# Depthwise taps of the query/key stage: tile 0 as band matrices on TensorE over regrouped rows, tiles 1 and 2 wholly on VectorE

### What does this kernel compute?

```python
qkv = conv1x1(gn(x), w_qkv) + b_qkv            # 192 -> 576 channels
qkv = depthwise_conv3x3(qkv, w_dw) + b_dw      # SAME, nine taps per channel
q, k, v = split(qkv)
q, k = normalised over all pixels, by head     # needs the sum of squares of each channel
attn = softmax(q k^T * temperature)            # the gram matrix, summed over all 65536 pixels
out = (attn v) w_out + b_out;  x = x + out
# second layer: x + scans over rows, columns and diagonals of gn(x)
```

### Which lines change?

Tile 0: the 10 rows of `y` of 12 channels are copied by DMA onto 120 partitions (one row on each), for two chunks side by side (2 x 256 columns), in 11 groups. One product with a band matrix of 121 x 96 makes the three vertical taps of 12 channels x 8 rows; three of them, shifted by one column each, make all nine, and a row of ones adds the bias. ScalarE evicts each group into one of three `rows_out`, and two DMAs bring it back into `acc` of the two chunks. This happens once per two chunks, after the jobs of the even one. Tiles 1 and 2: ScalarE makes the first tap, VectorE the other eight of each; the products of ScalarE and the adding DMAs are gone. The sum of q^T k stays in one PSUM bank over all chunks of an image, and is copied once; a third bank serves the transposes. The squares are made in halves, one after each job.

```diff
-def build(nc, xc, w_qkv, w_out, a_mat, g_mat, vec128, vec96, vec_scan, select, dup_d, mask_d, x1_d, part_d, out, H, W):
+BAND_CH = 12
+BAND_IN = R + 2
...
+QK_DVE_TILES = (1, 1, 2) + (1, 2) * 6 + (2,)
 
 
 def qk_dve_order():
...
-    mine = {0: ALL_TAPS[len(QK_PE_TAPS):], 1: ALL_TAPS[1 + len(QK_DMA_TAPS[1]):], 2: ALL_TAPS[1 + len(QK_DMA_TAPS[2]):]}
-    ops = [(0, tap) for tap in mine[0]] + [(j, tap) for pair in zip(mine[1], mine[2]) for j, tap in zip((1, 2), pair)]
+    ops = [(j, ALL_TAPS[1 + QK_DVE_TILES[:n].count(j)]) for n, j in enumerate(QK_DVE_TILES)]
     return [(j, tap, max((m for m in range(n) if ops[m][0] == j), default=None)) for n, (j, tap) in enumerate(ops)]
...
-    NADD = 2
+    NT = 3
+    NG = len(BANDS)
+    NO = 3
...
-        prod = {j: sb(ctx, f"prod{j}", [128, NPX]) for j in (1, 2)}
-        diag = sb(ctx, "diag", [128, len(QK_PE_TAPS), 128])
+        band_w = sb(ctx, "band_w", [128, NG * 3, BAND_CH * R])
+        rows_in = sb(ctx, "rows_in", [128, NG, 2, W + 2])
+        rows_out = [sb(ctx, f"rows_out{s}", [128, 2, W]) for s in range(NO)]
         qk_t = [sb(ctx, f"qk_t{s}", [128, 384]) for s in range(4)]
-        junk = sb(ctx, "junk", [128, NPX], BF16)
...
-        t_ps = [pb(ctx, f"t_ps{s}", [128, PSUM_BANK]) for s in range(2)]
-        gram_ps = [pb(ctx, f"gram_ps{s}", [128, PSUM_BANK]) for s in range(2)]
+        t_ps = [pb(ctx, f"t_ps{s}", [128, PSUM_BANK]) for s in range(NT)]
+        gram_ps = pb(ctx, "gram_ps", [128, PSUM_BANK])
...
+                def edge_rows(c):
+                    if c > 1:
+                        sp.wait_ge(s_rows, 16 * NG * (c - 1))
+                    sp.dma_start(y[c % 2][0][:, 0:2, :], y[(c - 1) % 2][0][:, R:R + 2, :]).then_inc(s_edge0, 16)
+                    if c > 1:
+                        sp.wait_ge(s_dw, NDW * (c - 1))
+                    for j in (1, 2):
+                        sp.dma_start(y[c % 2][j][:, 0:2, :], y[(c - 1) % 2][j][:, R:R + 2, :]).then_inc(s_edge[c % 2], 16)
+                def regroup_in(c):
+                    sp.wait_ge(s_yev, 3 + JOBS * c + 2)
+                    if c > 0:
+                        sp.wait_ge(s_edge0, 16 * c)
+                    else:
+                        sp.wait_ge(s_top, 4)
+                    if c % 2 == 0 and c > 0:
+                        sp.wait_ge(s_tap, NG * (c // 2))
+                    if c == NCH - 1:
+                        sp.wait_ge(s_bottom, 1)
+                    for g, (c0, n) in enumerate(BANDS):
+                        sp.dma_start(rows_in[0:BAND_IN * n, g, c % 2, :], y[c % 2][0][c0:c0 + n, :, :]).then_inc(s_rows, 16)
+                def regroup_out(m):
+                    if m > 0:
+                        sp.wait_ge(s_t, PT * 2 * m)
+                        sp.wait_ge(s_sq, 6 * 2 * m)
+                    for g, (c0, n) in enumerate(BANDS):
+                        sp.wait_ge(s_tev, NG * m + g + 1)
+                        for k in range(2):
+                            sp.dma_start(acc[k][0][c0:c0 + n, :], rows_out[(NG * m + g) % NO][0:R * n, k, :]).then_inc(
+                                s_out0[(NG * m + g) % NO], 16)
...
                 load(0)
+                sp.dma_start(band_w[:, :, :], band_d).then_inc(s_band, 16)
                 load(1)
+                regroup_in(0)
                 for c in range(NCH):
                     if c + 1 < NCH:
                         sp.wait_ge(s_yev, 3 + JOBS * (c + 1))
-                        if c > 0:
-                            sp.wait_ge(s_dw, NDW * c)
-                        for j in range(3):
-                            sp.dma_start(y[(c + 1) % 2][j][:, 0:2, :], y[c % 2][j][:, R:R + 2, :]).then_inc(s_edge[(c + 1) % 2], 16)
+                        edge_rows(c + 1)
                     if c + 2 < NCH:
                         load(c + 2)
+                    if c + 1 < NCH:
+                        regroup_in(c + 1)
+                        if c % 2 == 0:
+                            regroup_out(c // 2)
                 for s in range(2):
...
-                for c in range(NCH):
-                    for i in range(NADD):
-                        for j in (1, 2):
-                            if i == 0:
-                                pool.wait_ge(s_acc, 2 * c + j)
-                            pool.wait_ge(s_prod, 2 * NADD * c + 2 * i + j)
-                            pool.dma_start(acc[c % 2][j][:, :], prod[j][:, :], accum_op=ALU.add).then_inc(s_added[j], 16)
+                nc.gpsimd.memset(rows_in[:, :, :], 1.0).then_inc(s_top, 1)
+                pool.wait_ge(s_yev, 3 + JOBS * (NCH - 1) + 2)
+                nc.gpsimd.memset(y[1][0][:, R + 1, :], 0.0).then_inc(s_bottom, 1)
                 pool.wait_ge(s_yev, 3 + JOBS * NCH)
-                for j in range(3):
+                for j in (1, 2):
                     nc.gpsimd.memset(y[1][j][:, R + 1, :], 0.0).then_inc(s_bottom, 1)
-                for j in (1, 2):
-                    pool.wait_ge(s_added[j], 16 * NADD * NCH)
...
-                        pe.wait_ge(s_qkt, PT * c + t - 1)
+                    n = PT * c + t
+                    if n >= NT:
+                        pe.wait_ge(s_qkt, n - NT + 1)
                     for j in range(3):
-                        ins = nc.tensor.transpose(t_ps[t % 2][:, 128 * j:128 * j + 128], acc[c % 2][j][:, 128 * t:128 * t + 128], ident)
+                        ins = nc.tensor.transpose(t_ps[n % NT][:, 128 * j:128 * j + 128], acc[c % 2][j][:, 128 * t:128 * t + 128], ident)
...
-                                               stop=(t == PT - 1 and hp == 1), skip_group_check=True)
+                        ins = nc.tensor.matmul(gram_ps[0:KC, KC * hp:KC * hp + KC], qk_t[t % 4][:, KC * hp:KC * hp + KC],
+                                               qk_t[t % 4][:, C + KC * hp:C + KC * hp + KC], start=(c == 0 and t == 0 and hp == 0),
+                                               stop=(c == NCH - 1 and t == PT - 1 and hp == 1), skip_group_check=True)
...
-                def taps(c):
-                    if c > 0:
-                        pe.wait_ge(s_edge[c % 2], 48 * ((c + 1) // 2))
-                    else:
-                        pe.wait_ge(s_top, 3)
-                    pe.wait_ge(s_yev, 3 + JOBS * c + 2)
-                    for q in range(UNITS):
-                        if UNITS * c + q >= 2:
-                            pe.wait_ge(s_tev, UNITS * c + q - 1)
-                        for n, tap in enumerate(QK_PE_TAPS):
-                            ins = nc.tensor.matmul(tap_ps[q % 2][:, :], diag[:, n, :], shifted(c, 0, tap, q * UR, UR),
-                                                   start=(n == 0), stop=(n == len(QK_PE_TAPS) - 1))
+                def band_products(m):
+                    pe.wait_ge(s_rows, 16 * NG * (2 * m + 2))
+                    for g, (c0, n) in enumerate(BANDS):
+                        if NG * m + g >= 2:
+                            pe.wait_ge(s_tev, NG * m + g - 1)
+                        for dx in range(3):
+                            ins = nc.tensor.matmul(tap_ps[(NG * m + g) % 2][0:R * n, :], band_w[0:BAND_IN * n + 1, 3 * g + dx, 0:R * n],
+                                                   rows_in[0:BAND_IN * n + 1, g, :, dx:dx + W], start=(dx == 0), stop=(dx == 2))
                         ins.then_inc(s_tap, 1)
...
-                pe.wait_ge(s_diag, len(QK_PE_TAPS))
-                taps(0)
+                pe.wait_ge(s_band, 16)
...
-                                if c > 2:
-                                    pe.wait_ge(s_gadd, c - 1)
+                                for s in range(NO):
+                                    pe.wait_ge(s_out0[s], 32 * out_uses(s, (c + 1) // 2))
...
                     if nxt:
-                        taps(c + 1)
+                        if c % 2 == 0:
+                            band_products(c // 2)
...
                 def start_acc(c, j):
+                    if c > 0:
+                        act.wait_ge(s_edge[c % 2], 32 * ((c + 1) // 2))
+                    else:
+                        act.wait_ge(s_top, 3)
+                    if c >= 2:
+                        act.wait_ge(s_t, PT * (c - 1))
+                        act.wait_ge(s_sq, 6 * (c - 2) + 4)
+                    act.wait_ge(s_yev, 3 + JOBS * (c + 1))
                     nc.scalar.activation(acc[c % 2][j][:, :].rearrange("p (r w) -> p r w", w=W), shifted(c, j, ALL_TAPS[0], 0, R),
...
-                def evict_taps(c, q):
-                    act.wait_ge(s_tap, UNITS * c + q + 1)
-                    nc.scalar.activation(acc[c % 2][0][:, q * 512:(q + 1) * 512], tap_ps[q % 2][:, :], ACT.Identity,
-                                         bias=v128[:, 0, VEC_BDW:VEC_BDW + 1]).then_inc(s_tev, 1)
-                def product(c, i, j):
-                    before = NADD * c + i
-                    if before > 0:
-                        act.wait_ge(s_added[j], 16 * before)
-                    tap = QK_DMA_TAPS[j][i]
```

(147 more changed lines are left out.)

6 lines of the change are left out of this document (1 added, 5 removed).

### Where does the old version spend its time?

The page is one execution under the profiler, slowest core; times in us unless marked ns, Lnnn a source line. Parts: engine busy times, 40 slices in busy tenths (PEclk is TensorE's granted clock), DMA queues, the critical chain, the costliest instruction groups (busy, mean ns, idle before and its releaser), DMA issues. The chain is left out here.

```text
span 7094.8 us, 69046 instructions
## 1 busy us (share of the span) xinstructions
PE 6168.1 (87%) x27814; PEld 3177.5 (45%) x27814; DVE 5761.3 (81%) x4623; ACT 4025.2 (57%) x4279; POOL 348.2 (5%) x671
## 2 busy tenths in 40 slices
PE   0388888889679888898869999999995999979998
PEld 0245555555445555555534444444442444434444
DVE  8577878777758787777769999999995888867776
ACT  0166666666546666666636665666665777722221
POOL 0000000000000000000000000000000111100000
PEclk9999999999899999999989999999997999989999
DMA  9556555565355655656524555545545999979997
GB/s 414 216 117 148 120 141 138 123 146 120 84 129 121 141 128 132 142 121 146 114 95 160 178 170 185 171 168 180 176 160 151 242 259 260 253 282 391 384 382 320
DMA packets 765807, 1331.54 MB, mean 188 GB/s; under 512 B 21328, under 2 KB 612144, under 8 KB 693808
## 3 DMA queue, kind: packets, MB, share of 16 engines
q1 hardware_dynamic: 728624, 1058.69, 43.9%
q0 software_dynamic: 36864, 268.45, 18.6%
HBM read 707.49 MB, written 301.99 MB: 142 GB/s over the span
## 5 line engine op out<-in xcount | busy, mean ns | idle before, releaser
L550 DVE SCALAR_TENSOR_TENSOR acc<-y,v,acc 128x2048 f32<-128x2048 f32 x1088 | 2495.4, 2347 | 764.3 <-DMA acc<-prod 629.7
L927 DVE SCALAR_TENSOR_TENSOR acc<-y,v,acc 128x2048 f32<-128x2048 f32 x672 | 1530.8, 2347 | 32.1 <-ACT acc L839 32.1
L455 ACT ACTIVATE y<-y_ps,bias_y 128x1024 f32<-128x1024 f32 x384 | 428.6, 1116 | 844.4 <-PE y_ps L385 725.8
L414 PE MATMUL tap_ps<-y,diag 128*128 128x512 f32 x2048 | 891.6, 593 | 0.0
L393 PE MATMUL t_ps<-ident,acc 128*128 128x128 f32 x3072 | 534.0, 287 | 390.2 <-ACT qk_t L462 258.2
L379 PE MATMUL y_ps<-x_hi,wq_hi 128*128 128x512 f32 x1536 | 784.5, 636 | 46.5 <-ACT y L455 45.1
L414 PEld LDWEIGHTS tap_ps<-y,diag 128*128 128x128 f32 x2048 | 382.3, 189 | 462.4 <-issue 462.4
L393 PEld LDWEIGHTS t_ps<-ident,acc 128*128 128x128 f32 x3072 | 331.6, 142 | 556.3 <-ACT qk_t L462 314.6
L462 ACT ACTIVATE qk_t<-t_ps 128x384 f32<-128x384 f32 x1024 | 458.2, 488 | 136.7 <-PE t_ps L393 75.4
L1254 ACT ACTIVATE w_x<-w_x,u_add,u_mul 128x2048 f32<-128x2048 f32 x96 | 192.4, 2084 | 591.9 <-DMA w_x<-x_d 591.9
L1062 ACT ACTIVATE h_u<-h_x,u_add,u_mul 128x1024 f32<-128x1024 f32 x192 | 417.7, 2241 | 183.8 <-DVE h_h L1156 162.3
(11 more groups left out here) (193 smaller groups left out, 7749.3 us busy)
## 6 DMA issues: line engine op xcount, KB each, us to landing
acc<-prod POOLq DMA_DIRECT2D x256, 1024.0 KB, 8.8
x_half<-xc SPq DMA_DIRECT2D x64, 1536.0 KB, 10.3
res<-xc SPq DMA_DIRECT2D x64, 1536.0 KB, 10.2
x_d<-xb SPq DMA_DIRECT2D x96, 1024.0 KB, 8.5
h_x<-x_d SPq DMA_DIRECT2D x96, 1024.0 KB, 9.1
part_d<-h_x SPq DMA_DIRECT2D x96, 1024.0 KB, 8.5
w_x<-x_d SPq DMA_DIRECT2D x48, 2048.0 KB, 17.0
w_p<-part_d SPq DMA_DIRECT2D x48, 2048.0 KB, 13.0
```

Of the source, the lines that this page charges most:

```text
L414: ins = nc.tensor.matmul(tap_ps[q % 2][:, :], diag[:, n, :], shifted(c, 0, tap, q * UR, UR), start=(n == 0), stop=(n == len(QK_PE_TAPS) - 1))
L455: nc.scalar.activation(at, y_ps[:, :, :].rearrange("p h (r w) -> p h r w", w=W), ACT.Identity, bias=bias_y[:, j, b:b + 1]).then_inc(s_yev, 1)
L550: nc.vector.scalar_tensor_tensor(a, shifted(c, j, tap, 0, R), weight(j, tap), a, ALU.mult, ALU.add).then_inc(s_dw, 1)
L927: nc.vector.scalar_tensor_tensor(a, y[s][j][:, dy:dy + R, dx:dx + W], v128[:, 3 if j < 2 else 4, tap:tap + 1], a, ALU.mult, ALU.add).then_ ...
```

### How fast was the old version?

| | |
|---|---|
| time, median of three runs | 7098.28 us (7095.69 to 7099.74) |
| profiled execution | 7096.59 us, span 7094.8 us |
| PE busy | 6168.1 us, 87% of the span |
| DVE busy | 5761.3 us, 81% |
| ACT busy | 4025.2 us, 57% |
| VectorE taps of this stage (L550) | 1088 instructions, 17 for each of 64 chunks; 2495.4 us busy |
| idle of VectorE just before them | 764.3 us, of which 629.7 us ended by the DMA that adds `prod` to `acc` |
| TensorE taps of tile 0 (L414) | 2048 instructions, 32 for each chunk; 891.6 us busy |

### What happened to the run time?

Faster: a run takes 4.3% less time than it did.

The changed kernel takes 6787.65 us (median of four, 6784.88 to 6796.95) against 7096.98 us beside it: ratio 0.9567, 95% interval 0.9551 to 0.9584. It is 309 us faster, where 180 were forecast; the time lies inside the stated range, 8 us above its lower end.

The account below looks back on a forecast made before the run. The prediction took TensorE as the new bound: 44.6 us of work plus 2.1 us of waits make 46.7 us a chunk instead of 49.35, saving 170 us over 64 chunks and some 10 at the image ends: 7098 - 180 = 6918 us, range 6780 to 7070.

Parts of the forecast that it names:

- TensorE is the new bound: Value stage after the change: VectorE needs 36.7 us of taps a chunk, TensorE about 44.6 us, so TensorE sets the pace.
- The change does not unload TensorE: Tap products on TensorE: 66 band instructions for two chunks, 33 each, where 32 took 13.93 us; 44.2 becomes about 44.6 us.
- 44.6 us of TensorE's work and 2.1 us of waits: 46.7 us a chunk, after 49.35: Each chunk of the stage: TensorE's work plus an allowance for all waits; saving 64 x (49.35 - 46.7) = 170 us.
- the rounds of 7.2 us: TensorE's rounds of job and transposes before: stretches of 7.2 us go with ScalarE's four product instructions a chunk; no saving given.
- Some 10 us more at the ends: Ends of the two images: waits for DMA disappear, saving some 10 us beyond the 170 us of the chunks.
- The next transposes wait for the last copy, about 3 us after the products; 22 return copies take 25 us, just enough: After the band products: transposes wait for the last regrouped group; SyncE's 22 copies at 1.14 us fit 28 us of products.
- Copies of 12 partitions take 4 us a group and the kernel ends slower: Tile 0's copies: 4 us a group instead of 2.6, 52.6 us a chunk, about 7306 us; chance of slower 0.15.

### Why was the prediction right in kind and too small in size?

**The main cause.** The kernel got faster because ScalarE no longer makes products between the evictions that TensorE waits for. In the kernel before, each product of 1.99 us in two of the six rounds of a chunk (a round is one job and the transposed pieces after it) held TensorE for 2.0 us. In the old kernel without the adding DMAs, taking ScalarE's products out as well, and nothing else, brought 6988.24 us down to 6740.07: 248 us. With every adding DMA kept and the products made only in the first chunk it took 6765.79 us instead of 7089.15. The other parts of the change were measured too: taking out the adding DMAs alone gave 101 us (7089.15 to 6988.24), the changed kernel with two PSUM banks for the transposes took 141 us more than the old one without products and adds (6880.63 against 6740.07), and its third bank gave 93 us back (6880.63 to 6787.65). 101 + 248 - 141 + 93 is 301 us, by construction the way from 7089.15 to 6787.65; the full change is 309 us against 7096.98, which the kernel before took beside it. In the profile of the change TensorE's idle time before transposes fell from 390 us to 82 us. That this is again 308 us is in part chance: all its idle time fell by 274 us (38 us more before the jobs), and its busy time by 36, although the band products take 25 us more than the diagonal taps.

**"TensorE is the new bound."** Half right. TensorE had been the bound for most of a chunk before as well. VectorE's 630 us of waiting for DMAs, the figure that catches the eye, was largely slack: with the adds removed it waited 655 us for its first tap instead. What those waits did cost is the 101 us of that run: about 75 us of TensorE's idle before transposes (390.2 to 315.6) and 28 us of busy time in the jobs' products (784.5 to 756.1), which ran more often at the full clock (granted clock 1.00 from 1000 to 1500 us, 0.98 before).

**"The change does not unload TensorE."** Right. 66 band products for two chunks took 28.6 us without a gap, 14.3 a chunk, against 13.9 for the 32 diagonal ones.

**"44.6 us of TensorE's work and 2.1 us of waits: 46.7 us a chunk, after 49.35."** Measured over long stretches of whole chunks it is 45.94 us after (505.35 to 1699.87 us, 26 chunks) and 49.55 before (463.22 to 1801.14, 27 chunks): 3.6 us saved, 231 us over 64 chunks, where 2.65 and 170 were forecast. The term that was off is TensorE's work: it was busy 43.85 us of a chunk, not 44.6, and idle 2.09. The 44.6 were the 44.2 of the kernel before and 0.4 for the band products, and left out the third PSUM bank, which the prediction does not mention. With two banks, the changed kernel took 47.22 us a chunk, 44.67 busy and 2.55 idle (537.92 to 1671.18 us, 24 chunks), and 6880.63 us in all, ratio 0.9703 for 0.9567: 93 us. The rounds with three pieces went from 5.29 to 4.98 us with the third bank.

That the 2.1 us of waits came out as 2.09 is in part luck. 1.2 us a chunk are the wait for the last return copy, which was foreseen; 0.9 us are a wait for ScalarE, which makes its two first taps ahead of the eviction of a job and holds TensorE for 1.81 us once per two chunks. The prediction also named the rounds of 7.2 us that ScalarE's products cause, but put no number to them: its sum drops them unsaid, since it starts from TensorE's busy time. They are 4.0 of the 5.3 us that TensorE idled in a chunk before.

**"Some 10 us more at the ends."** It was 75 us, the other half of what the forecast missed. The value stage begins 306 us earlier (VectorE's first instruction there at 3626.2 before and 3320.1 after); less the 231 this leaves 75. In each image VectorE had waited in the last chunk (12.0 and 10.9 us) for the cleared bottom row, because GpSimd cleared it only after issuing that chunk's adds; and the first tap of the first image comes 10.7 us earlier (338.0 to 327.2 us), that of the second 14 us sooner after the first image's sum is finished (69.2 us, now 55.5). These make 47 us; the other 28 were not traced one by one.

**"The next transposes wait for the last copy, about 3 us after the products; 22 return copies take 25 us, just enough."** Right in size: 22 issues took 25.5 us from 1088.85. The transposes began 5.4 us after the band products, not 3, but one job lies between, and of each pair of chunks TensorE lost 2.3 to 2.5 us in the six pairs from 1000 to 1500 us. Just enough also means no reserve: with a third of the band products left out the kernel took 6811.19 us, not less than with all (ratios 0.9597 and 0.9567), since each group then waited for an output buffer and the transposes waited 6.6 us.

**"Copies of 12 partitions take 4 us a group and the kernel ends slower."** Did not happen. With a third of the band products left out, when the copies were the limit, a group of 2 x 96 KB went every 2.36 us, about 83 GB/s.

**What the tap form itself gave.** These runs show no gain of its own. With two transpose banks the changed kernel took 6880.63 us, and the old form without products and adds 6740.07: all nine taps on all tiles, tile 0 by bands, cost 141 us over a kernel that leaves two taps of two tiles out. (The two also differ in where the sum of q^T k is kept and in the squares made in halves; these were not measured apart.) The band form makes room: it takes tile 0 off VectorE, which then makes eight taps of tiles 1 and 2 each, and so leaves ScalarE only their first. Whether another split would have freed ScalarE more cheaply was not tried.

### What carries over to other kernels?

A long idle time of one engine, put down to a DMA, is not the price of that DMA: look at what the engine with the fullest schedule waits for, and ask for each of those waits what its releaser had been doing just before. An instruction of a half-idle engine (ScalarE was 57% busy) can cost its full length when it stands in program order ahead of an eviction that TensorE waits for: here 1.99 us of ScalarE cost 2.0 us of TensorE, while the same instruction during TensorE's taps cost nothing that shows. Move it out of the round, or give the round one more PSUM bank, before rewriting arithmetic; here the products' removal gave 248 us and the bank 93. The changed kernel still has one such place, ScalarE's two first taps ahead of a job's eviction, 1.81 us per two chunks, some 58 us in all (32 x 1.81, an estimate). And before lightening an engine that seems to be the bound, compare the second limit: here it was 2.36 us against 2.60 us a group.

### What did the runs show of the hardware?

A wait can cost more than its length. After the wait of 2.42 us for the last copy, the next six transposes took 1.34 us instead of 0.88 and the next four products of 512 columns 3.12 us instead of 1.98; after the wait of 6.63 us in the kernel with two of three band products, these products took 3.07. The granted clock of the kernel after was 0.50 in each microsecond from 1118 to 1121 us and 0.80 in the next: TensorE ran at 1.2 GHz instead of 2.4, in each of the six pairs of chunks from 1000 to 1500 us. The Trainium skill, page "TensorE: Matmul & The Clock Gate", section "What's actually happening", says that the low clock is the default and that activity releases the full one; the rows agree in that the slow products follow a pause.

What brings the low clock in the kernel before is not explained. There it appears at 1047.96 us (3.11 us for the same four products), behind a wait of 2.0 us for an eviction. From 1000 to 1500 us that kernel has a granted clock of 0.98, and so has the changed one. Without the adding DMAs it is 1.00, though the waits of 2.0 us are all there; with all the adds but products made only in the first chunk it is 1.00 too. So neither the adds alone nor these waits alone lower it by as much; why it is lower with both was not isolated.

The last return copies were issued by 1114.37 us (1113.04 + 1.33) and the transposes began at 1117.79: 3.4 us from the end of issue to use, for copies within SBUF of 64 KB each, with other copies in flight. The Trainium skill, page "DMA: Bandwidth & Descriptors", section "Anatomy of one DMA — SWDGE (gpsimd) path", gives a fixed cost of about 2 us per DMA, most of it the receipt of the last write. That is for DMAs issued by GpSimd; these come from SyncE, and no run here splits their 3.4 us.
